# Second attention of a two-layer gated cross-attention block: scores and maxima by row halves, products by column halves, in blocks

## The chip, the cores and the metric

The kernel runs on all 8 cores of one Trainium2 chip. Each core takes 256 of the 2048 query rows and all 1601 context rows, and writes its own 256 rows of the result; the cores exchange nothing. The metric is device time in microseconds (us) of the slowest core; less is better. Engines are called as in the profile: PE is TensorE's matmul stream, PEld its weight loads, DVE is VectorE, ACT ScalarE, POOL GpSimd, SP the engine that issues DMAs.

## The reference, cut to what matters

Two layers, each of a cross attention and a feed-forward part, all added to x through tanh gates. The change concerns the attention of the second layer (16 heads of 64, no bias, no positions), and in passing the weight of the first feed-forward part (`ffn_w` below).

```python
def _L1_xattn_ref(query, key, value, w_q, w_k, w_v, w_o):
    ...
    q = (query @ w_q).reshape(B, Q, HEADS, HEAD_DIM).transpose(0, 2, 1, 3)
    k = (key @ w_k).reshape(B, Kl, HEADS, HEAD_DIM).transpose(0, 2, 1, 3)
    v = (value @ w_v).reshape(B, Kl, HEADS, HEAD_DIM).transpose(0, 2, 1, 3)
    scores = jnp.einsum('bhqd,bhkd->bhqk', q, k) * scale
    attn = jax.nn.softmax(scores, axis=-1)
    out = jnp.einsum('bhqk,bhkd->bhqd', attn, v)
    out = out.transpose(0, 2, 1, 3).reshape(B, Q, HEADS * HEAD_DIM)
    return out @ w_o
...
x = x + jnp.tanh(g_xattn[0]) * _L0_xattn_ref(_layernorm(x, axis=-1), ctx_1024, ...)
x = x + jnp.tanh(g_ffn[0]) * _L0_ffn_ref(_layernorm(x, axis=-1), L0_ffn_weight, L0_ffn_bias)
x = x + jnp.tanh(g_xattn[1]) * _L1_xattn_ref(_layernorm(x, axis=-1), ctx_1024, ctx_1024, ...)
x = x + jnp.tanh(g_ffn[1]) * _L1_ffn_ref(_layernorm(x, axis=-1), L1_ffn_router_w, L1_ffn_w1, L1_ffn_w2)
```

The last part is a mixture of 8 experts, the best two of each row.

## The kernel before

The order on every engine is written out by hand; engines meet by semaphores alone. After a start (context, keys and values of the first attention) come the first attention in 4 iterations, a bridge (first feed-forward part, and projections of the second attention for its first three head pairs), the second attention in 8 iterations n of one head pair each, and the experts.

**An iteration of the second attention** has 13 units u (key tiles of 128, the last of 65). PE does `score` for a unit, then what the unit has beside it, then on odd units `weigh` for two units (three units at the head of the next iteration are taken over from the one before). Beside the units stand: `chunk` (L1255 on), 16 per iteration, raw scores of the next head pair in pieces of 128 queries by 400 keys, whose row maxima DVE takes (`chunk_max`, L871); the fills of head pair n + 2 for n of 1 to 5 (`FSLOTS`), nine steps: `queries1`, four times `keys1`, four times `values1`; `turn_maxima` at u = 11, `denominators` at 3 and `output` at 8, both for n - 1.

**Layouts.** fp32 accuracy is made of fp16 high and low parts. Of a head pair, head j's high keys lie in rows 64j to 64j + 63 of `KAB[s][:, 0, j]`, and a DMA of SP (`double_keys`) copies them to the other 64 rows; `QA` holds the high queries in one row half and the low ones in the other, so one product over 128 rows gives Kh·Qh + Kh·Ql (L1340). `KAB[s][:, 1, j]` holds low keys and a row of ones, `QB` high queries and the negated maximum: L1341 adds Kl·Qh minus the maximum. A unit is four such products of 256 columns into one of two banks (`SBANK`), which ACT exponentiates (L637). A chunk is one product over 128 rows (L1289), its banks alternate between two; the fills alternate between two others (`FBANK`). `split_product` (L1147) is the projections' inner loop, three products for each half of the contraction, `weigh` (L1361) two half-width products per unit, one per head, in fp32.

**Evacuation.** Since the two heads' keys go to different planes, ACT takes each key chunk in two copies of 64 rows (L571), DVE its low part in two operations (L852); queries are two copies, two more into `QB`, and two subtractions. For the third head pair POOL makes three of the low parts from copies (`keys1_copy`, L496). POOL also clears the slots (`clear_slot`) and adds up the exponentials for the denominators (L509), except in the last iteration, where DVE does (`add_last`, L956).

**Experts' weights** are loaded one expert ahead by SP, split into high (ACT, L647) and low (DVE, L943, twice per iteration at u = 11 and 12).

## Time and profile before

| | |
|---|---|
| median of 3 runs | 425.65 us (425.65 to 425.96) |
| the profiled execution | 425.55 us, of which 423.6 us is the span on its slowest core (core 5) |
| spans of the 8 cores | 421.8 to 423.6 us |
| busy share of the span | PE 94%, PEld 60%, DVE 75%, ACT 60%, POOL 38% |
| chain that ended last | PE 75%, DVE 12%, ACT 5%, issue 4%, DMA 3% |

The share of a busy engine is an average over stages. A matmul's end is modelled, so a busy PE need not be PE at its peak: what a product costs is read from the distance between the starts of two products that follow each other. PEclk is the granted clock of TensorE, 1.00 being the higher of its two levels.

### The profile page before, as it was taken

The page shows a single profiled execution, that of the slowest core. Times are in us where ns is not written, and L with a number is a line of the kernel's source. Part 1 is how long each engine was busy: PE and PEld are TensorE (multiplying, and loading weights), DVE is VectorE, ACT ScalarE, POOL GpSimd, SP SyncE. Part 2 cuts the span into 40 slices and gives each one's busy share as a digit, 9 for nine tenths or more (in the row PEclk, how much of TensorE's full clock was granted, in tenths as well). Part 3 has the DMA queues.
Part 4 walks back from the last instruction along what each step waited for, and adds up shares of the span by engine and source line. Part 5 has one row for each costly group of instructions (what it writes and reads, how often), then busy time and mean ns, then how long its engine had stood idle before and what let it go on. Part 6 is the DMA issues. An engine that isn't in the chain of part 4 may idle for free.

```text
span 423.6 us, 8737 instructions; the slowest of 8 cores (421.8 to 423.6 us)
## 1 busy us (share of the span) xinstructions
PE 399.6 (94%) x3422; PEld 256.2 (60%) x3422; DVE 315.9 (75%) x607; ACT 254.4 (60%) x477; POOL 162.1 (38%) x156
## 2 busy tenths in 40 slices
PE   5988999999999997899999999999999988999997
PEld 5566544444343775555675766757657544588886
DVE  4798798949755778877978889788797889566443
ACT  3664777575788346666756668575775556216442
POOL 1321210079900400458654655537555682000000
PEclk9899999999999999999999999999999999899999
DMA  7958930000000105102113121131111600000000
GB/s 182 207 107 215 271 105 2 2 1 3 2 2 0 40 2 137 42 2 74 31 36 101 39 60 43 40 100 40 51 50 40 171 29 2 2 0 2 2 2 26
DMA packets 14618, 23.93 MB, mean 56 GB/s; under 512 B 1211, under 2 KB 9788, under 8 KB 14564
## 3 DMA queue, kind: packets, MB, share of 16 engines
q1 hardware_dynamic: 14161, 23.09, 20.6%
q8 instruction: 27, 0.44, 0.4%
q10 hardware_dynamic: 416, 0.28, 0.3%
q14 instruction: 14, 0.11, 0.1%
HBM read 17.37 MB, written 0.26 MB: 42 GB/s over the span
## 4 chain that ended last, share of the span: by engine, by line
PE 75%; DVE 12%; ACT 5%; issue 4%; DMA 3%; SPq 0%; POOL 0%; ACTq 0%; DVEq 0%; POOLq 0%
PE bank L1147 24%; PE bank L1361 16%; PE bank L1340 6%; DVE MX L871 6%; PE bank L1341 5%; PE bank L1289 5%; PE bank L1332 3%; ACT PB L637 3%; PE bank L1282 3%; PE bank L1391 3%; DMA U<-ctx_t 2%; PE bank L1138 2%; PE bank L1224 1%; PE bank L1185 1%; PE bank L1326 1%
## 5 line engine op out<-in xcount | busy, mean ns | idle before, releaser
L871 DVE TENSOR_REDUCE MX<-bank 128x1 f32<-128x400 f32 (+1 forms) x256 | 133.3, 565 | 44.7 <-PE bank L1289 30.0
L637 ACT ACTIVATE PB<-bank 128x512 f32<-128x512 f32 (+1 forms) x208 | 120.6, 595 | 61.7 <-PE bank L1341 36.0
L509 POOL TENSOR_TENSOR ACC<-ACC,PB 128x512 f32<-128x512 f32 (+1 forms) x77 | 105.8, 1375 | 68.9 <-ACT PB L637 33.4
L1361 PE MATMUL bank<-PB,U 128*32 128x256 f32 (+2 forms) x520 | 48.0, 391 | 0.1
L1361 PE MATMUL bank<-PB,R 128*64 128x256 f32 (+1 forms) x312 | 43.4, 397 | 0.0
L1340 PE MATMUL bank<-QA,R 128*128 128x256 f16 (+1 forms) x156 | 38.9, 278 | 0.2 <-ACT PB L637 0.2
L1341 PE MATMUL bank<-QB,R 128*128 128x256 f16 (+1 forms) x156 | 38.4, 274 | 0.0
L1147 PE MATMUL bank<-W1H,CTL 128*128 128x128 f16 (+1 forms) x208 | 36.3, 219 | 0.0
L1147 PE MATMUL bank<-W1H,CTH 128*128 128x128 f16 (+1 forms) x208 | 36.3, 219 | 0.0
L1147 PE MATMUL bank<-W1L,CTH 128*128 128x128 f16 (+1 forms) x208 | 36.3, 219 | 0.0
L852 DVE SCALAR_TENSOR_TENSOR R<-bank,R 64x400 f16<-64x400 f32 (+1 forms) x48 | 27.6, 575 | 8.6 <-ACT R L571 7.3
L1282 PE MATMUL bank<-U 109*128 109x400 f16 (+2 forms) x128 | 32.6, 314 | 0.7 <-DVE MX L871 0.5
L1332 PE MATMUL bank<-U 109*128 109x512 f16 (+1 forms) x88 | 32.1, 386 | 0.4
L894 DVE RECIPROCAL REC<-bank 128x64 f32<-128x64 f32 x48 | 24.8, 537 | 10.1 <-PE bank L1371 8.9
L1289 PE MATMUL bank<-R,QA 128*128 128x401 f16 (+1 forms) x96 | 28.9, 335 | 2.5 <-DVE QA L863 1.0
L571 ACT ACTIVATE R<-bank 64x400 f16<-64x400 f32 (+1 forms) x48 | 24.0, 500 | 7.2 <-PE bank L1147 6.1
L1361 PEld LDWEIGHTS bank<-PB,R 128*64 128x64 f32 (+1 forms) x312 | 19.1, 138 | 15.0 <-issue 7.2
L748 ACT ACTIVATE PB<-bank 128x512 f32<-128x512 f32 (+1 forms) x32 | 17.0, 605 | 17.7 <-PE bank L1147 17.7
L1340 PEld LDWEIGHTS bank<-QA,R 128*128 128x128 f16 (+1 forms) x156 | 15.4, 99 | 18.7 <-issue 13.1
L1361 PEld LDWEIGHTS bank<-PB,U 128*32 128x32 f32 (+2 forms) x520 | 14.5, 113 | 19.8 <-issue 13.5
L588 ACT ACTIVATE R<-bank 128x512 f32<-128x512 f32 (+1 forms) x24 | 12.1, 514 | 20.8 <-PE bank L1147 20.8
L451 POOL TENSOR_SCALAR U<-ACC 96x512 f16<-96x512 f32 x6 | 3.8, 636 | 52.8 <-ACT ACC L530 52.8
(194 smaller groups left out, 801.3 us busy)
## 6 DMA issues: line engine op xcount, KB each, us to landing
S<-w SPq DMA_DIRECT2D x14, 512.0 KB, 5.5
R<-R SPq DMA_DIRECT2D x12, 200.1 KB, 3.0
U<-W1H SPq DMA_DIRECT2D x6, 200.1 KB, 4.2
U<-ctx_t SPq DMA_DIRECT2D x3, 400.0 KB, 9.2
R<-wk SPq DMA_DIRECT2D x1, 1024.0 KB, 9.2
R<-wv SPq DMA_DIRECT2D x1, 1024.0 KB, 11.7
WQ<-wq SPq DMA_DIRECT2D x1, 1024.0 KB, 14.4
WO<-wo SPq DMA_DIRECT2D x1, 1024.0 KB, 16.8
```

What stands on the lines that cost most here:

```text
L509: nc.gpsimd.tensor_tensor(out=ACC[0:kr, n % 2, :], in0=ACC[0:kr, n % 2, :], in1=PB[0:kr, s % PR, :], op=ALU.add).then_inc(p_added, 1)
L637: nc.scalar.activation(PB[0:kr, s % PR, :], SBANK[s % 2][0:kr, :], ACT.Exp, scale=L.scale).then_inc(exp_done[l], 1)
L852: nc.vector.scalar_tensor_tensor(out=KAB[s][rows, 1, j, c0:c0 + w], in0=bank[rows, 0:w], scalar=1 / WSCALE, in1=KAB[s][rows, 0, j, c0:c0 + ...
L871: nc.vector.tensor_reduce(MX[:, i, qt, ch:ch + 1], MBANK[l][c % len(MBANK[l])][:, 0:w], axis=AX.X, op=ALU.max).then_inc(mx_reduced[l], 1)
L894: nc.vector.reciprocal(REC[:, at], EBANK[:, at]).then_inc(rec_done[l], 1)
L1147: last = mm(o, lhs[x](k), rhs[y](k), start=i == 0, stop=i == len(steps) - 1)
L1282: last = mm(o[:, after:w], QP[0:TERMS, p, at], KP[0:TERMS, p, c0 + after:c0 + w], start=True, stop=True)
L1289: last = mm(o[:, 0:w], QA[:, s, at], KAB[s][:, 0, j, c0:c0 + w], start=True, stop=True)
L1332: last = mm(o[0:kr, :], KP[0:TERMS, p, kt], QP[0:TERMS, p, :], start=True, stop=True)
L1340: mm(o[0:kr, cols], KAB[r][:, 0, j, kt], QA[:, r, cols], start=True, stop=False)
L1341: last = mm(o[0:kr, cols], KAB[r][:, 1, j, kt], QB[:, r, cols], start=False, stop=True)
L1361: last = mm(OBANK[rows, 0:TC], v, PB[0:kr, s % PR, TC * j:TC * j + TC], start=t == 0, stop=t == KT - 1)
```

## The change

It rewrites the second attention on every engine.

- **Scores by row halves.** `KH` and `KL` hold the high and low keys of both heads, head j in rows 64j on; `QH`, `QL` the queries, `MROW` the negated maxima and `ONEROW` a row of ones, all alike. `score_step(s)` issues four products over 64 rows (Kh·Qh, Kh·Ql, Kl·Qh, ones·max) for head 0 of unit s, and alternately the same four for head 1 of unit s - 1, so the two go to different banks; there are three banks (`SBANK1`). Head 1 waits for `first_head`, the end of head 0's last product in the step before.
- **Maxima by row halves.** `chunk_pair` issues the same piece of both heads, each over 64 rows, of the high parts alone; 8 pairs per iteration.
- **Column halves.** For the fills, `keys1`, `values1` (but for the last tile of 65 keys), `queries1`, and also `output`, each product of 128 output rows becomes two of 64 (`halves_product`); `turn_maxima` gets 64 wide.
- **Blocks.** The 13 units are 7 blocks (1, then six of 2). A block has its score steps, with a pair of maxima between them or behind them, then everything by column halves: `turn_maxima`, `denominators` or `output`, `weigh` for the units that the block before completed, then the fills. Maxima and fills share three banks in one order (`shared`); each use waits until the use three before it has been evacuated (`free_shared`).
- **Evacuation.** One ACT copy and one DVE operation of 128 rows per key chunk, one each per query; the `QB` copies, the doubling DMAs, the slots' clearing and POOL's low parts go. Three low parts of the third head pair go to DVE, two of them among the first maxima (`LOWS_AMONG`).
- **Order of ACT and DVE** by blocks; the experts' low parts come both in the last block.
- **Elsewhere.** The load of `ffn_w` goes to another place and behind `v0_mm`, the last on SP before the experts.

```diff
-        QA = sb("QA", [P, RING, 2 * TC], F16)
-        QB = sb("QB", [P, RING, 2 * TC], F16)
+        QH = sb("QH", [P, RING, TC], F16)
+        QL = sb("QL", [P, RING, TC], F16)
+        MROW = sb("MROW", [P, RING, TC], F16)
+        ONEROW = sb("ONEROW", [P, P], F16)
...
-        FBANK = (BANK[2], BANK[6])
+        SHARED = BANK[0:3]
+        FIRST_M = [BANK[0], BANK[1], BANK[7]]
         SBANK = BANK[3:5]
+        SBANK1 = [BANK[3], BANK[4], BANK[6]]
...
+        BLOCKS = [range(0, 1)] + [range(u, u + 2) for u in range(1, KT, 2)]
+        FILLS = [(0, 1), (2, 3), (4,), (5,), (), (6,), (7, 8)]
+        BETWEEN_STEPS = [(), (1,), (2,), (3,), (4,), (6,), ()]
+        AFTER_STEPS = [(0,), (), (), (), (5,), (7,), ()]
...
+        LOWS_AMONG = {3: 1, 9: 2}
...
-            load(FW[:, :, :], a["ffn_w"].rearrange("(i p) e -> p i e", p=P), fw_loaded)
             load(WQ1[:, :, :], ...)
             load(WO1[:, :, :], ...)
-            def double_keys(p):
...
+            sp.wait_ge(v0_mm, KT)
+            load(FW[:, :, :], a["ffn_w"].rearrange("(i p) e -> p i e", p=P), fw_loaded)
...
-                for j in range(2):
-                    rows = slice(64 * j, 64 * j + 64)
-                    nc.scalar.activation(KAB[s][rows, 0, j, c0:c0 + w], bank[rows, 0:w], ACT.Copy,
-                                         scale=1 / WSCALE).then_inc(kv_hi, 1)
+                nc.scalar.activation(KH[p % RING][:, c0:c0 + w], fill_bank(p, c)[:, 0:w], ACT.Copy,
+                                     scale=1 / WSCALE).then_inc(kv_hi, 1)
...
+            def attention1():
+                for n in range(L1.iters):
+                    for b in range(len(BLOCKS)):
...
+                        if n and b == 3:
+                            reciprocal_piece(1, n - 1, 2)
+                        for k in (*max_pairs(n, BETWEEN_STEPS, b), *max_pairs(n, AFTER_STEPS, b)):
+                            chunk_max(1, n + 1, 2 * k)
+                            chunk_max(1, n + 1, 2 * k + 1)
+                        if n and b == 2:
+                            for i in range(2):
+                                reciprocal_piece(1, n - 1, i)
+                        if n and b == 3:
+                            reciprocal_piece(1, n - 1, 3)
+                            divide(1, n - 1)
...
+                        for e, i in split_low(n, b):
+                            expert_low(e, i)
...
+            def halves_product(o, lhs, rhs):
+
+                steps = [(k, x, y) for k in range(KC) for x, y in PARTS]
+                for i, (k, x, y) in enumerate(steps):
+                    for h in range(2):
+                        half = slice(64 * h, 64 * h + 64)
+                        last = mm(o(half), lhs[x](k, half), rhs[y](k), start=i == 0, stop=i == len(steps) - 1)
+                return last
...
+            def free_shared(*use):
+
+                at = turn_of[use] - len(SHARED)
...
+                kind, n, i = shared[at]
+                if kind == "m":
+                    pe.wait_ge(mx_reduced[1], L1.chunks * n + i + 1)
+                elif i == 0:
+                    pe.wait_ge(q1_lo, n + 1)
+                elif i <= NCH:
+                    pe.wait_ge(kv_lo, NCH * n + i)
                 else:
+                    pe.wait_ge(kv_vout, NCH * n + i - NCH)
...
+            def chunk_pair(n, k):
...
+                for c in (2 * k, 2 * k + 1):
+                    j, qt, ch = chunk_of(1, n, c)
+                    c0, w = CHUNKS[ch]
+                    rows = slice(64 * j, 64 * j + 64)
+                    mm(max_bank(1, n, c)[:, 0:w], QH[rows, r, P * qt:P * qt + P], KH[r][rows, c0:c0 + w],
+                       start=True, stop=True).then_inc(mx_scored[1], 1)
...
+            def score_step(s):
+
+                parts = [(j, s - j) for j in range(2) if 0 <= s - j < L1.iters * KT]
+                if s < L1.iters * KT:
+                    n, u = divmod(s, KT)
+                    if s >= 3:
+
+                        pe.wait_ge(exp_done[1], s - 2)
...
+                for part in range(4):
+                    for j, v in parts:
...
+                        keys_, queries = ((KH[r][rows, kt], QH[rows, r, :]), (KH[r][rows, kt], QL[rows, r, :]),
+                                          (KL[r][rows, kt], QH[rows, r, :]), (ONEROW[rows, 0:kr], MROW[rows, r, :]))[part]
+                        if (j, part) == (1, 0):
+                            pe.wait_ge(first_head, v + 1)
+                        last = mm(SBANK1[v % 3][0:kr, TC * j:TC * j + TC], keys_, queries, start=part == 0, stop=part == 3)
+                        if part == 3:
+                            last.then_inc((first_head, scored[1])[j], 1)
...
+            def attention1():
+                for n in range(L1.iters):
+                    for b, units in enumerate(BLOCKS):
+                        for u in units:
...
+                            if u > units[0]:
+                                for k in max_pairs(n, BETWEEN_STEPS, b):
+                                    chunk_pair(n + 1, k)
+                            score_step(n * KT + u)
+                        for k in max_pairs(n, AFTER_STEPS, b):
+                            chunk_pair(n + 1, k)
+                        if b == len(BLOCKS) - 1 and n + 1 < L1.iters:
+                            turn_maxima(1, n + 1)
+                        if n and b == 2:
+                            denominators(1, n - 1)
+                        if n and b == 4:
+                            output(1, n - 1)
+                        for v in weighed1(n, b):
+                            weigh(1, v)
+                        for step in fill_steps(n, b):
+                            free_shared("f", n + 2, step)
...
```

## Rows read from the trace of the kernel before

**Rows 1.** Windows by stage, core 5: length; busy (count) per engine; PEclk; DMA.
```profile
core 5: us, PE busy (x) PEld busy (x) DVE busy (x) ACT busy (x) POOL busy (x), PEclk, DMA share, GB/s
168.25:178.16 9.91, 8.62 (x67) 5.34 (x66) 9.69 (x21) 7.00 (x16) 5.34 (x6) 1.00 0.23 61
178.16:195.00 16.84, 15.34 (x111) 8.65 (x111) 12.01 (x22) 11.29 (x20) 10.13 (x8) 1.00 0.01 2
...
221.87:248.68 26.81, 26.81 (x240) 17.84 (x238) 21.95 (x37) 17.90 (x35) 14.97 (x12) 1.00 0.19 56
...
329.10:349.15 20.05, 18.61 (x133) 10.15 (x132) 16.17 (x26) 11.55 (x21) 14.67 (x12) 1.00 0.39 105
349.15:369.25 20.10, 17.90 (x125) 9.99 (x125) 16.05 (x22) 9.13 (x17) 3.31 (x2) 0.92 0.00 1
```

**Rows 2.** Timeline of PE, third iteration: weigh, score, chunk, keys; start, length.
```profile
229.86 0.34 PE L1289 MATMUL bank<-R,QA 128*128 128x400 f16 x1
230.14 1.08 PE L1361 MATMUL bank<-PB,U 128*64 128x256 f32 x8
231.15 0.28 PE L1340 MATMUL bank<-QA,U 128*128 128x256 f16 x1
...
231.60 0.33 PE L1289 MATMUL bank<-R,QA 128*128 128x400 f16 x1
231.77 0.33 PE L1147 MATMUL bank<-CTH,W1H 128*128 128x400 f16 x1
```

**Rows 3.** Timeline of PE, same iteration: values (24 products), output, chunk.
```profile
236.93 0.22 PE L1147 MATMUL bank<-W1H,CTH 128*128 128x128 f16 x1
...
238.21 0.22 PE L1147 MATMUL bank<-W1H,CTL 128*128 128x128 f16 x1
...
239.82 1.04 PE L1391 MATMUL bank<-WO,OO 128*128 128x256 f32 x4
240.70 0.50 PE L1289 MATMUL bank<-R,QA 128*128 128x400 f16 x2
```

**Rows 4.** Timeline of PE after the attention: identity products, router.
```profile
373.03 3.73 PE L1138 MATMUL bank<-IDF 128*128 128x128 f32 x32
...
379.02 0.45 PE L1147 MATMUL bank<-RTP,Z 128*128 128x8 f16 x12
379.32 0.27 PE L1147 MATMUL bank<-Z,U 128*128 128x256 f16 x1
```

**Rows 5.** Timelines of PE and DVE, iteration 0: chunks and their maxima.
```profile
180.02 0.82 PE L1289 MATMUL bank<-R,QA 128*128 128x400 f16 x2 [0.48 <-DVE MX L871]
...
186.13 0.33 PE L1289 MATMUL bank<-R,QA 128*128 128x401 f16 x1
...
179.39 2.07 DVE L871 TENSOR_REDUCE MX<-bank 128x1 f32<-128x401 f32 x4 [1.23 <-PE bank L1289]
...
186.50 1.66 DVE L871 TENSOR_REDUCE MX<-bank 128x1 f32<-128x401 f32 x3 [1.15 <-PE bank L1289]
```

**Rows 6.** The page's costliest groups: busy us, mean ns | idle before.
```profile
L871 DVE TENSOR_REDUCE MX<-bank 128x1 f32<-128x400 f32 (+1 forms) x256 | 133.3, 565 | 44.7 <-PE bank L1289 30.0
...
L852 DVE SCALAR_TENSOR_TENSOR R<-bank,R 64x400 f16<-64x400 f32 (+1 forms) x48 | 27.6, 575 | 8.6 <-ACT R L571 7.3
```

**Rows 7.** Timelines of DVE and PE around the last two iterations.
```profile
347.10 4.38 DVE L943 SCALAR_TENSOR_TENSOR W1H<-S,W1H 128x1024 f16<-128x1024 f32 x2
351.40 3.42 DVE L943 SCALAR_TENSOR_TENSOR W1L<-U,W1L 128x1024 f16<-128x1024 f32 x2
...
355.88 0.69 DVE L956 TENSOR_TENSOR ACC<-ACC,PB 128x512 f32<-128x512 f32 x1 [0.46 <-ACT PB L637]
...
360.99 1.64 PE L1391 MATMUL bank<-WO,OO 128*128 128x256 f32 x4 [2.14 <-DVE OO L901]
```

**Rows 8.** Timeline of ACT, end of the first attention.
```profile
137.14 1.02 ACT L571 ACTIVATE R<-bank 64x400 f16<-64x400 f32 x2
138.18 1.08 ACT L637 ACTIVATE PB<-bank 65x512 f32<-65x512 f32 x2
```

More of the change, by code:

```diff
@@ L1216, in values1 @@
                     at = P * (t - VTILES[i][0])
[L1217 to L1218 removed]
+                    if p >= AHEAD and kr == P:
+                        last = halves_product(lambda half: bank[half, at:at + P],
+                                              [lambda k, half, X_=X_: X_[:, k, t * P + half.start:t * P + half.stop] for X_ in (CTH, CTL)],
+                                              [lambda k, W=W: W[:, 1, k, cols] for W in (W1H, W1L)])
+                    else:
+                        last = split_product(bank[0:kr, at:at + P], [lambda k, X_=X_: X_[:, k, t * P:t * P + kr] for X_ in (CTH, CTL)],
+                                             [lambda k, W=W: W[:, 1, k, cols] for W in (W1H, W1L)])
@@ L1248, in chunk, with queries1 @@
-            def chunk(l, n, c):
-                L = LS[l]
-                i, qt, ch = chunk_of(l, n, c)
+            def queries1(p, part=None):
+                for k in range(KC) if part is None else (part,):
+                    if p >= AHEAD:
+                        for h in range(2):
+                            last = mm(query_bank(p)[64 * h:64 * h + 64, 0:TC], WQ1[:, k, p * P + 64 * h:p * P + 64 * h + 64], YT[:, k, :],
+                                      start=k == 0, stop=k == KC - 1)
+                    else:
+                        last = mm(query_bank(p)[:, 0:TC], WQ1[:, k, p * P:p * P + P], YT[:, k, :], start=k == 0, stop=k == KC - 1)
+                if part in (None, KC - 1):
+                    last.then_inc(q1_mm, 1)
@@ L1342, in score @@
-                last.then_inc(scored[l], 1)
+                    pe.wait_ge(exp_done[0], s - 1)
+                if t == 0:
+                    pe.wait_ge(m_row[0], 2 * n + jp + 1)
+                o = SBANK[s % 2]
+                p = 2 * n + jp
+                if t < CROSS // P:
+                    for block in range(2 * NT):
+                        j, cols = block // NT, slice(P * block, P * block + P)
+                        own = block % NT == t
+                        last = mm(o[:, cols], KP[0:TERMS, p, kt], QP[0:TERMS, p, cols], start=True, stop=not own)
+                        if own:
+                            last = mm(o[:, cols], IDP[:, p, :], XTAB[:, t, j, :], start=False, stop=j > 0)
+                        if own and j == 0:
+                            last = mm(o[:, cols], IDP[:, p, :], XTAB[:, t, 2, :], start=False, stop=True)
+                else:
+                    last = mm(o[0:kr, :], KP[0:TERMS, p, kt], QP[0:TERMS, p, :], start=True, stop=True)
@@ new lines, in attention0 @@
+                        if n == L.iters - 1 and u in K1_SLOTS:
+                            if u == min(K1_SLOTS):
+                                pe.wait_ge(w1_low, 16)
+                            if K1_SLOTS[u] == 3:
+                                pe.wait_ge(kv_lo, 1)
+                            keys1(0, K1_SLOTS[u])
+                        for v in L.weighed(s):
+                            weigh(0, v)
+                for v in range(total - 2, total):
+                    weigh(0, v)
@@ L1518, in _ @@
             queries1(0)
-            pe.wait_ge(kv_lo, 2 * (2 * NCH))
+            pe.wait_ge(kv_lo, 2 * NCH)
             keys1(2, 1)
             pe.wait_ge(kv_vout, 9)
-            for c in range(L1.chunks):
-                chunk(1, 0, c)
-                if c < len(AMONG):
-                    kind, step, part = AMONG[c]
+            for k in range(L1.chunks // 2):
+                chunk_pair(0, k)
+                for kind, step, part in AMONG[2 * k:2 * k + 2]:
                     if kind == "k":
```

516 lines of the change are left out of this document (234 added, 282 removed).

## The prediction

> **What bounds the kernel now.** I read the windows by stage first, since the change touches one stage and a share of the whole span says little about it. The iterations of the second attention that carry fills (n = 1 to 5; one of five windows is shown, they differ by 0.07) take 26.81 each, and PE is busy in all of it, DVE in 21.95, ACT in 17.90; the first takes 16.84, the last two 20.05 and 20.10, where PE has 1.4 and 2.2 of idle time [rows 1]. So five iterations are bound by PE, and there only shorter PE work counts; three are bound by who waits for whom.
>
> PE's work is then read from the distances of starts in its timeline. A score product takes 0.11 (231.15 to 231.60, four), a chunk or a keys product 0.17 [rows 2], a values product 0.056 (236.93 to 238.21, 23 steps), an fp32 product of 256 columns 0.22 (output, four from 239.82 to 240.70) [rows 3]. Eight half-width fp32 products of `weigh` take 1.01 (230.14 to 231.15), four of 0.22 and 0.13 more: two halves run side by side. The first starts 0.28 behind a chunk that takes 0.17 otherwise [rows 2]. So one visit to half width costs 0.11 + 0.13, about 0.25, beside its products. An iteration with fills: scores 52 × 0.11 = 5.7, chunks 16 × 0.17 = 2.7, keys 24 × 0.17 = 4.1, values 78 × 0.056 = 4.4, queries and output 8 × 0.22 = 1.8, weigh 26 × 0.22 = 5.7, denominators 0.4, turned maxima 0.1, eight visits 2.0. That makes 26.9 against the 26.81 of the window [rows 1], so nothing large is missing.
>
> **The change, iterations 1 to 5.**
> - Scores: two heads of 64 rows side by side, 4 products each instead of 4 of 128 rows in all, so 52 pairs for 52 products. No row shows row halves. Ends: 0.11 a pair, as column halves behave [rows 2], and 0.22, one after the other (+5.7 per iteration). I take 0.11, being nearest in kind.
> - Maxima: 8 pairs for 16 products, -1.4 (at the other end 0).
> - Visits: seven instead of eight (denominators go into a block's visit), -0.25. The values' tile of 65 keys stays at full width inside the last one: one change more, +0.1.
> - Values by column halves: 72 pairs. Ends: 0.056 a pair, and 0.11 if the halves go one after the other, +3.9. For the low end speak weigh's halves [rows 2], and that a product with its load of weights comes every 0.025 in the router (twelve from 379.02 to 379.32), so two in 0.056 can be issued. An fp32 identity product of 128 columns comes every 0.11 (32 in 3.73) [rows 4], twice the 0.056 of its fp16 sister, as its columns alone ask for: fp32 loads hide there with no room to spare. I take 0.060, +0.3. Keys have 0.17 a pair, above the 0.11 of the bad end: nothing, and queries and output as well.
> - A rule speaks against this part: the Trainium skill, TensorEngine Tiling (Array Packing), Restrictions and Gotchas, says that column tiling turns off the fast load of weights. By its page TensorE: Matmul & The Clock Gate, LDWEIGHTS, 64 columns then load in some 53 ns, an estimate; if the two loads of a pair followed each other, a pair would take 0.11 and the kernel 437. No run here shows a half-width fp16 load yet.
> - Three shared banks. Pairs 4 and 5, and 6 and 7, stand one step apart, and the later one needs the bank of the earlier one's first maximum. DVE starts 0.37 after a chunk's start (186.13, 186.50), a maximum takes 0.565 [rows 6], PE follows 0.06 later (179.39 + 0.565, then 180.02) [rows 5]: 1.0 in all. Between lie a pair and a step, 0.17 + 0.44. PE stands 0.4, twice: +0.8. Everything behind on PE waits with it. Other uses are a `weigh` (1.0) or more apart, and I cost them at nothing; if that cover goes, a fill waits for a copy and a low part, about 0.5 + 0.6 [rows 6, 8].
> - `first_head`: head 1's first product waits for head 0's last one of the step before, which ends 0.28 after its start [rows 2]; with the 0.06 of above 0.34, where head 1 would come 0.11 later, or 0.28 with a pair of maxima between. Lost: 0.23 in the last block, 0.06 in five: +0.5. Both waits' ends: 0, and twice the price.
> - DVE loses four low parts of 0.575 [rows 6] and ACT four copies of 0.5 [rows 8]. Neither bounds here [rows 1]: nothing. POOL's sums and the doubling DMAs likewise; with the DMAs SP loses its waits for keys, and only experts' loads stand behind them, which wait for DVE anyway.
>
> Sum: 26.81 - 1.4 - 0.25 + 0.1 + 0.3 + 0.8 + 0.5 = 26.9, no change in five iterations. Ends without serial row halves: 25.3 and 31.8.
>
> **The other stages.**
> - Iteration 0: scores 5.7, maxima 1.4, turned 0.1, ten units of weigh 4.4, five visits 1.25, waits of above 1.3, and 1.3 for the first three pairs, which have no weigh between them (each waits 1.0 for a bank, and the first for the third queries' low part): 15.4 for 16.84, -1.4.
> - Iteration 6: scores 5.7, weigh 5.7, maxima 1.4, output, denominators and turned maxima 1.4, seven visits 1.75, waits 1.3, and 0.3 because ACT copies the turned maxima behind two exponentials (1.1 [rows 8]) with no fill to cover it: 17.5. The same items of now come to 17.6, and 2.4 of 20.05 are waits [rows 1]. -2.5.
> - Iteration 7: `output` waited 2.14 for the divide, behind four experts' operations of DVE (4.38 and 3.42) and five adds that begin with the one at 355.88; its products then took 1.64 instead of 1.04, and PEclk is 0.92 [rows 1, 3, 7]. In the new order two adds of 0.69 stand ahead of the divide, not five, so some 0.6 of the wait remains. Scores 5.8, sixteen units of weigh 7.0, output and denominators 1.3, eight visits 2.0, `first_head` 1.4, wait 0.6: 18.1, for 20.10; I take -1.9, and 0 as the other end, should PE stand as long.
> - Before the attention: DVE is busy in 9.69 of 9.91 while it takes the first 16 maxima [rows 1]. Ahead of them four low parts of 0.575 less make 2.3 of DVE work, of which I take 1.5 off the start, as PE and ACT have their own part in it; two low parts of 0.575 among them give 1.15 back: -0.4, ends -1.5 and +1 (a pair of maxima and its neighbours on PE take 0.17 + 0.25 + 0.7, DVE needs 2 × 0.53). The third low part and the queries' go behind the maxima, where DVE had room.
> - First attention's last iteration: each of four key chunks takes ACT one copy of 0.5 less; the last delays the exponentials that end it [rows 8]: -0.5, ends -1 and 0. The `ffn_w` load passes two loads on SP and a wait; its reader comes an attention later, and behind it stand only experts' loads, which wait longer. Slots' clearing and the smaller zeroing on POOL: nothing.
>
> The sum: 5 × 0.1 - 1.4 - 2.5 - 1.9 - 0.4 - 0.5 = -6.2. The profiled execution took 425.55 (423.6 of span and 1.95 around it), 0.1 below the median of 425.65. So 425.55 - 6.2 = 419.3.
>
> **Rivals.**
> - Values' halves don't hide their loads (slower): at 0.11 a pair 72 × 0.05 × 5 = +18, so 437. It decides from where a pair takes 0.08: 0.02 × 360 pairs eat the gain. For it: nothing in the trace has two half-width products in so short a time. Against it stand weigh's halves and the router [rows 2, 4]. Chance 0.15.
> - The row halves don't do what they say, wholly or in part: every 0.01 that a pair takes more than 0.11 costs 52 × 8 × 0.01 = 4.2. Serial, with no gain on maxima, 419 + 46 + 11 = 476; only row halves that were never run together here speak for it. Chance 0.07. The Trainium skill, TensorE: Matmul & The Clock Gate, Part 3: Packing small matmuls, has four row tiles in 3.07 of the ideal 4; a pair would take 0.14 by that, an estimate, and the kernel some 432, which no run here shows yet.
> - Waits weigh more: PE, in order, stands at each block's fills or scores for one more evacuation. One of 1.0 per iteration makes +5: 424. For it speaks that three banks now serve what four did; against it that DVE and ACT have 5 and 9 of 26.8 to spare [rows 1]. Chance 0.15.
> - Waits weigh less (loads of weights and semaphores overlap what I added up): 25.6 per iteration, 5 × 1.3 less: 413, chance 0.11.
>
> **How the numbers follow.** My forecast, 419.3 with 415 to 423 as its own range, has 0.52. A run of this kernel tells 0.2% (0.85) from no change. Faster: 0.52 + 0.11 + 0.04 of the third rival = 0.67; same 0.07; slower 0.26. The range leaves out the serial row halves and the upper half of the first rival: 411 to 433.
>
> **What would show it.** The two heads' score products should start as pairs, 0.11 from pair to pair; chunks as pairs of 0.17; values' pairs near 0.06. A fill iteration should take 26 to 27, the last two 17.5 and 18.1. PE should stand some 0.4 ahead of pairs 5 and 7, and `output` in the last iteration under 1. I am wrong if pairs start one after the other, if values take over 0.08 a pair, or if the fill iterations move by more than 1.

## The result and the profile after

Runs of both kernels on one chip gave 422.57 us (421.34 to 423.49) for the changed kernel and 425.96 us (425.65 to 427.14) for the one before: a ratio of 0.991, 95% interval 0.9885 to 0.9941. The profiled execution took 423.23 us, 421.4 of it the span of the slowest core.

In the profiled executions the spans of the cores lay within 1.8 us of each other before and lie 4.8 apart now; in the other executions on record, two slow ones of the kernel before left out, it is 1.7 to 4.5 before and 3.2 to 4.7 now. The view by cores, span and mean granted clock, of the changed kernel:

```profile
core 2: 421.4 us, clock 0.980
...
core 4: 416.6 us, clock 0.990
core 5: 416.8 us, clock 0.990
```

Core 5, which the rows of before show, went from 423.6 to 416.8, 6.8 less; the metric, the slowest core, lost 3.4. The attention's iterations that carry fills are alike on all cores to 0.01. The difference arises before them: core 2 begins the attention at 179.79 and core 5 at 175.96. Core 2 had a granted clock of 0.83 and 0.91 in its first two stretches of 20 us, where core 5 had 0.91 and 0.95 (windows of both); that nothing else delayed it was not tried.

The 6.8 is not all the change's work. Before, core 5 met a stretch at the lower clock in its last iteration, as cores 2 and 7 did; on the other five that iteration took 18.45 to 18.57, and not the 20.10 of [rows 1]. Its window on core 4 of the kernel before, with the clock at 1.00 where [rows 1] have 0.92 for core 5:

```profile
348.98:367.45 18.47, 16.27 (x125) 9.33 (x125) 16.05 (x22) 9.12 (x17) 3.31 (x2) 1.00 0.01 1
```

So some 1.6 of core 5's 6.8 are the end of that stretch. The cores that began the attention early and kept their clock in the last iteration took 421.8 to 421.9 before (1, 4 and 6) and 416.6 to 416.9 after (4, 5 and 7): there the change is worth about 5.0, where the metric gained 3.4. All that follows is core 5 unless another is named.

Its windows by stage, in the columns of [rows 1]: the end of the bridge, iterations 0, 2, 6 and 7 of the second attention.

```profile
166.00:175.96 9.96, 7.97 (x63) 4.53 (x61) 9.49 (x22) 3.02 (x7) 0.00 (x0) 1.00 0.01 2
175.96:192.90 16.94, 15.36 (x159) 9.00 (x159) 11.97 (x21) 10.07 (x17) 10.37 (x8) 0.90 0.01 2
...
219.55:246.19 26.64, 26.11 (x394) 18.06 (x392) 17.83 (x31) 14.74 (x28) 14.57 (x12) 1.00 0.16 42
...
326.13:343.71 17.58, 16.77 (x189) 9.84 (x187) 14.86 (x26) 12.09 (x22) 13.24 (x11) 1.00 0.39 117
343.71:362.61 18.90, 17.97 (x185) 9.90 (x185) 16.97 (x21) 9.72 (x17) 4.88 (x3) 1.00 0.01 2
```

Against [rows 1]: start of the attention 178.16 to 175.96, iteration 0 16.84 to 16.94, the five with fills 26.81 to 26.65, iteration 6 20.05 to 17.58, iteration 7 20.10 to 18.90 (18.5 to 18.9, so longer, on the cores whose clock had stayed). PE, busy in all of a fill iteration before, now stands 0.53 in it. DVE's work there fell from 21.95 to 17.83, ACT's from 17.90 to 14.74.

The timeline of PE in iteration 2 answers to [rows 2, 3]: a pair of maxima, `weigh`, keys, a score step of four pairs, values by halves (24 pairs from 232.79), and the pairs 5 and 7 of the maxima.

```profile
219.99 0.35 PE L1327 MATMUL bank<-R,QH 64*128 64x401 f16 x2
220.27 1.08 PE L1415 MATMUL bank<-PB,R 128*64 128x256 f32 x8
...
222.73 0.34 PE L1162 MATMUL bank<-CTL,W1H 128*64 128x401 f16 x2
222.90 0.34 PE L1162 MATMUL bank<-CTH,W1L 128*64 128x401 f16 x2
223.17 0.28 PE L1394 MATMUL bank<-QH,U 64*128 64x256 f16 x2
...
223.51 0.27 PE L1394 MATMUL bank<-MROW,ONEROW 64*128 64x256 f16 x2
223.62 0.33 PE L1327 MATMUL bank<-R,QH 64*128 64x400 f16 x2
223.79 0.33 PE L1394 MATMUL bank<-QH,U 64*128 64x256 f16 x2
...
232.79 0.23 PE L1162 MATMUL bank<-W1H,CTH 128*64 128x128 f16 x2
...
234.08 0.23 PE L1162 MATMUL bank<-W1H,CTL 128*64 128x128 f16 x2
...
234.85 0.33 PE L1394 MATMUL bank<-QH,U 64*128 64x256 f16 x2
...
235.77 0.34 PE L1327 MATMUL bank<-R,QH 64*128 64x400 f16 x2 [0.26 <-DVE MX L852]
...
239.46 0.35 PE L1327 MATMUL bank<-R,QH 64*128 64x400 f16 x2 [0.26 <-DVE MX L852]
...
242.54 0.50 PE L1394 MATMUL bank<-QH,U 64*65 64x256 f16 x2
242.76 0.39 PE L1394 MATMUL bank<-QL,U 64*65 64x256 f16 x2
242.90 0.36 PE L1394 MATMUL bank<-QH,U 64*65 64x256 f16 x2
```

All halves go as pairs (x2). Four score pairs take 223.62 - 223.17 = 0.45, 0.11 each; a pair of maxima takes 0.17, a pair of keys 0.17, and 23 steps of values 1.29, 0.056 each. From the second step's first pair (234.85) to maxima pair 5 it takes 0.92 where four pairs want 0.45: PE stands some 0.47 there, and again at pair 7. In the last block, where a step follows a step directly, the wait on `first_head` takes 0.14 (0.22 and 0.14 from 242.54 on, for 0.11 each); behind a pair of maxima the next step comes after 0.17 (223.62 to 223.79), so nothing is lost there.

Two places lost what the sum had expected, the first iteration and the last. At the attention's start PE waits for the first maxima (DVE is busy in 9.49 of 9.96), then, behind the first score step, for the third queries' low part, and then its pairs come at twice their distance until 180.5. The timeline of PE:

```profile
174.66 0.30 PE L1342 MATMUL bank<-IDH,MS 128*64 128x128 f16 x2 [1.34 <-DVE MS L868]
...
177.33 0.52 PE L1327 MATMUL bank<-R,QH 64*128 64x401 f16 x2 [0.77 <-DVE QL L845]
177.62 0.44 PE L1394 MATMUL bank<-QH,R 64*128 64x256 f16 x2
177.83 0.44 PE L1394 MATMUL bank<-QL,R 64*128 64x256 f16 x2
...
180.72 0.38 PE L1394 MATMUL bank<-QH,R 64*128 64x256 f16 x2
180.83 0.38 PE L1394 MATMUL bank<-QL,R 64*128 64x256 f16 x2
```

The distances 0.21 and 0.11 belong to the lower level (1.2 GHz) and the higher (2.4). Every core has this stretch: 3.4 us on cores 3 to 7 (iteration 0 of 16.9 to 17.0), 6.8 on cores 0 to 2 (17.6 to 17.7). In the last iteration PE waits for GpSimd's sum ahead of the denominators, and 0.21 ahead of `output`, where it was 2.14 in [rows 7]. Its timeline there:

```profile
349.02 0.65 PE L1429 MATMUL bank<-ACC,ONES 128*64 128x256 f32 x4 [0.68 <-POOL ACC L515]
...
354.17 1.08 PE L1450 MATMUL bank<-WO,OO 128*64 128x256 f32 x8 [0.21 <-DVE OO L882]
```

### The profile page after: what moved, and what is told of

Read it like the earlier page. It is cut to its first block, busy times and chain, and to the rows that moved or that the text cites. A ratio compares the mean times of both kernels' runs of the same rounds, so it can differ in the third digit from the quotient of the medians.

```text
span 421.4 us, 10519 instructions; the slowest of 8 cores (416.6 to 421.4 us)
## 1 busy us (share of the span) xinstructions
PE 396.8 (94%) x4366; PEld 257.6 (61%) x4366; DVE 290.9 (69%) x573; ACT 228.4 (54%) x418; POOL 143.3 (34%) x144
## 4 chain that ended last, share of the span: by engine, by line
PE 74%; DVE 14%; issue 4%; ACT 3%; DMA 3%; POOL 0%; SPq 0%; ACTq 0%; DVEq 0%
PE bank L1153 16%; PE bank L1415 15%; PE bank L1394 11%; PE bank L1162 10%; DVE MX L852 6%; PE bank L1327 4%; PE bank L1368 3%; PE bank L1307 3%; ACT PB L622 2%; DMA U<-ctx_t 2%; PE bank L1450 2%; PE bank L1144 2%; DMA U<-W1H 1%; DVE REC L875 1%; PE bank L1200 1%
## 5 line engine op out<-in xcount | busy, mean ns | idle before, releaser
L1394 PE MATMUL bank<-QH,R 64*128 64x256 f16 (+1 forms) x312 | 45.7, 281 | 0.6 <-issue 0.6
L1394 PEld LDWEIGHTS bank<-QH,R 64*128 64x128 f16 (+1 forms) x312 | 20.9, 96 | 20.3 <-issue 9.3
L1394 PE MATMUL bank<-MROW,ONEROW 64*128 64x256 f16 (+1 forms) x208 | 32.9, 275 | 0.0
L458 POOL TENSOR_TENSOR RS<-VE,ROOT 128x2 f32<-128x2 f32 x4 | 3.4, 848 | 78.2 <-DVE VE L759 78.2
L839 DVE SCALAR_TENSOR_TENSOR R<-bank,R 128x400 f16<-128x400 f32 (+1 forms) x24 | 13.8, 577 | 21.7 <-ACT R L571 21.7
L1415 PEld LDWEIGHTS bank<-PB,R 128*64 128x64 f32 (+1 forms) x312 | 20.8, 136 | 11.5 <-issue 5.5
L1415 PEld LDWEIGHTS bank<-PB,U 128*32 128x32 f32 (+2 forms) x520 | 15.4, 113 | 18.4 <-issue 11.7
L739 ACT ACTIVATE PB<-bank 128x512 f32<-128x512 f32 (+1 forms) x32 | 16.9, 604 | 17.7 <-PE bank L1153 17.7
L1394 PE MATMUL bank<-QL,R 64*128 64x256 f16 (+1 forms) x156 | 25.9, 279 | 0.0
L571 ACT ACTIVATE R<-bank 128x400 f16<-128x400 f32 (+1 forms) x24 | 12.2, 507 | 19.3 <-PE bank L1162 14.6
L1368 PEld LDWEIGHTS bank<-U 109*128 109x128 f16 (+1 forms) x88 | 8.3, 97 | 21.4 <-ACT PB L622 14.5
L1162 PE MATMUL bank<-W1H,CTH 128*64 128x128 f16 x240 | 21.3, 219 | 0.0
```

What stands on the lines that cost most here:

```text
L739: nc.scalar.activation(to[:, half], BANK[i % 4][:, :], ACT.Gelu, scale=1 / WSCALE).then_inc(done, 1)
L1162: last = mm(o(half), lhs[x](k, half), rhs[y](k), start=i == 0, stop=i == len(steps) - 1)
L1368: last = mm(o[0:kr, :], KP[0:TERMS, p, kt], QP[0:TERMS, p, :], start=True, stop=True)
L1394: last = mm(SBANK1[v % 3][0:kr, TC * j:TC * j + TC], keys_, queries, start=part == 0, stop=part == 3)
L1415: last = mm(OBANK[rows, 0:TC], v, PB[0:kr, s % PR, TC * j:TC * j + TC], start=t == 0, stop=t == KT - 1)
```

## The experiments

Single executions differ by some us in when the attention begins. Where no ratio is given, kernels are therefore compared by the lengths of their iterations; those with fills repeat on all cores of a run to 0.02.

**The stretch at the lower clock, filled.** `keep_clock` issues identity products into a bank nobody reads.

```diff
+                if k >= 6:
+                    pe.wait_ge(kv_lo, 2 * NCH + 2)
+                    keep_clock(BANK[3], 4)
                 chunk_pair(0, k)
...
+            keep_clock(BANK[3], 10)
             turn_maxima(1, 0)
...
+                        if (n, b) == (0, 0):
+                            keep_clock(BANK[4], 6)
```

> The changed kernel with identity products (0.11 each, fp32, 128 columns) in the gaps where TensorE waits around the start of the second attention: four ahead of each of the last two of the first pairs of maxima, ten ahead of the first turned maxima, six behind the first score step. Theory A: the half-clock stretch at about 177 (3.4 us on cores 3 to 7, 6.8 on cores 0 to 2) follows from an engine that had stood for most of the microseconds before it; then it is gone on all cores, iteration 0 falls from 16.9 to about 15.3 (17.7 to 15.3 on cores 0 to 2), and the kernel from 422.6 to about 420.5. Theory B: the stretch comes from outside this core's TensorE; then it stays, iteration 0 stays at 16.9 to 17.7, and the kernel at 422.6 or up to 1 above for the added products.

Measured: 422.97, ratio 0.991 (0.9878 to 0.9943), no gain. The stretch is gone on all eight cores, but iteration 0 takes 16.75, and the attention starts later, at 178 to 182. The expectation had the price wrong: four products left eight records and took 0.98 (their start to that of the next maxima, 171.34 to 172.32), so an fp32 product is two passes of 0.11 ([rows 4] list passes), and 2.4 us of filling stood in a gap of 1.3. So half of it, and less (2, 2, 4 and 2 products):

> The changed kernel with fewer of the same identity products than before, since each turned out to be two passes, 0.22 in all: two ahead of each of the last two first pairs of maxima, four ahead of the first turned maxima, two behind the first score step, so that they fit into gaps of 0.5, 0.5, 1.3 and 0.8. Theory A (the half-clock stretch follows from a TensorE that had stood, and only the products' own length had eaten the gain): no stretch at the attention's start on any core, start not later than in the changed kernel, iteration 0 at 15.2 to 15.7, kernel at 420 to 421. Rival (the filling must be as dense as it was): the stretch comes back on some cores, iteration 0 at 16.7 to 17.7 there.

Measured: no stretch on any core, iteration 0 at 16.03 to 16.08 on all eight, and 420.27 in one execution. Theory A holds for the stretch, in that filling took it away on all eight cores, not for the size of iteration 0, which was to be 15.2 to 15.7; and the start is not earlier (176.14 for 175.64, least delayed core of each). The windows of 173 to 180 in the changed kernel, then with the fewer products:

```profile
173.00:176.00 3.00, 1.66 (x9) 0.94 (x10) 2.61 (x8) 0.75 (x3) 0.00 (x0) 1.00 0.00 0
176.00:180.00 4.00, 3.23 (x28) 1.87 (x29) 2.38 (x5) 0.99 (x3) 0.00 (x0) 0.63 0.01 4
```
```profile
173.00:176.00 3.00, 2.73 (x24) 2.06 (x24) 2.69 (x7) 0.44 (x2) 0.00 (x0) 1.00 0.00 0
176.00:180.00 4.00, 3.53 (x29) 2.29 (x31) 2.37 (x7) 1.68 (x4) 0.00 (x0) 1.00 0.01 4
```

PE busy in 1.66 of 3.00 ahead of it, and the clock fell to 0.63 in the mean; busy in 2.73, it stayed. The stretch costs 16.94 - 16.05 = 0.9 on core 5 and 1.6 on cores 0 to 2. A run below bears out the 16.05: with values at full width the order up to iteration 1 is unchanged, and its core 5, alone of the eight, had no stretch and took 16.04.

**The wait itself.** The third queries go into the gap of 1.34, and the first pair, which doesn't use their bank, no longer waits for them.

```diff
-            turn_maxima(1, 0)
             pe.wait_ge(kv_lo, 2 * NCH + 3)
             queries1(2)
+            turn_maxima(1, 0)
...
                 if at < 0:
+                    if at < -1:
+                        return
                     pe.wait_ge(q1_hi, AHEAD)
```

> The changed kernel with the third head pair's queries projected ahead of the first turned maxima (in a gap of 1.3) instead of behind them, and the first pair of maxima of the next head pair no longer waiting for the low part of these queries, whose bank it doesn't use. Theory A1: TensorE loses the gap of 0.77 behind the first score step, the first pair comes at about 176.4 instead of 177.33; the half-clock stretch stays, since the gaps ahead of it are not filled on balance: iteration 0 by 0.5 to 0.8 shorter (16.2), kernel 422.0. Theory A2: that gap was what let the clock fall: the stretch goes as well, iteration 0 at about 15, kernel 420.3. Theory B (waits hide one another): the wait only moves to the next pair of maxima, which VectorE takes after the same low part: iteration 0 within 0.2 of 16.9.

Measured: 419.64, ratio 0.983 (0.9797 to 0.9862); iteration 0 at 15.10 on all cores, with no stretch at the lower clock. Theory A2 came true. The wait is worth 16.05 - 15.10 = 0.95, the stretch the rest.

**Values at full width.**

```diff
-                    if p >= AHEAD and kr == P:
+                    if False:
                         last = halves_product(lambda half: bank[half, at:at + P],
```

> One part undone: the values' projections of the fills at full width (24 products of 128 columns each) instead of in column halves. Theory A: halves hide their loads of weights (0.056 a pair), so the products take the same time, and two of the three values' fills gain one more change of tiling, at about 0.11 each: iterations 1 to 5 at 26.85 instead of 26.65, kernel +1. Rival (the halves cost more than full width, as the prediction's 0.060 a pair had it): 72 products at 0.004 less outweigh the changes: 26.4 to 26.6, kernel -0.3 to -1.

Measured: 26.91 per iteration (26.85 in the first with fills), 0.26 more, and 422.99 in one execution; the rival fell. In PE's timeline of this kernel the products take the same time; the change of tiling ahead of them is new: from `weigh` to the first value 1.02, for 0.91 with halves.

```profile
231.94 1.08 PE L1415 MATMUL bank<-PB,U 128*64 128x256 f32 x8
232.96 0.23 PE L1153 MATMUL bank<-W1H,CTH 128*128 128x128 f16 x1
...
234.25 0.22 PE L1153 MATMUL bank<-W1H,CTL 128*128 128x128 f16 x1
```

**One head's products, then the other's.**

```diff
-                for part in range(4):
-                    for j, v in parts:
+                for j, v in reversed(parts):
+                    for part in range(4):
```

> One part undone: in a score step the four products of one head, then the four of the other, instead of alternating. Theory A: two row halves run side by side only where neighbours in the queue differ in their half; then a step takes 0.87 instead of 0.44 but for one overlap of 0.1 where the heads meet: about +0.33 times 13 per iteration, +4.3 each, iterations 1 to 5 at 31, kernel at 455 to 468. Theory B: the engine runs ahead within its queue and pairs them whatever their order: 26.65 each, kernel 422.6.

Measured: 27.34 per iteration, 0.69 more, and 426.46 in one execution: far from the 31 of theory A, and not quite B. The timeline of PE in this kernel shows why: head 1's products (65 columns of keys here) come first in the program, all four, yet head 0's first starts 0.02 behind head 1's first and ahead of its second.

```profile
251.10 0.29 PE L1394 MATMUL bank<-QH,U 64*65 64x256 f16 x1
251.12 0.28 PE L1394 MATMUL bank<-QH,R 64*128 64x256 f16 x1
251.24 0.27 PE L1394 MATMUL bank<-QL,U 64*65 64x256 f16 x1
251.24 0.27 PE L1394 MATMUL bank<-QL,R 64*128 64x256 f16 x1
```

A step still takes 0.45. What was lost lies behind a pair of maxima (0.36 to the next step for 0.17). That head 1's wait on `first_head` now stands at the front of the step is the likely reason; it was not tried by itself.

**Pairs of maxima further apart.** Pairs 4 and 6 go ahead of their block's first step.

```diff
-        BETWEEN_STEPS = [(), (1,), (2,), (3,), (4,), (6,), ()]
+        BEFORE_STEPS = [(), (), (), (), (4,), (6,), ()]
+        BETWEEN_STEPS = [(), (1,), (2,), (3,), (), (), ()]
```

> The changed kernel with pairs 4 and 6 of the maxima ahead of the first score step of their block instead of between its two steps, so that pairs 5 and 7 stand two steps behind them, not one. Theory A (a bank's turn of about 1.0 from chunk to free bank sets these waits): the two waits of some 0.33 fall to 0.1 or less each, and the step that now follows a step directly pays 0.07 more for the wait on the first head: iterations 1 to 5 at 26.65 - 0.66 + 0.2 + 0.14 = 26.3, kernel -1.5 to -2.5. Rival (the wait is for VectorE's whole queue, not for the turn of the bank): it stays, and the iterations stay at 26.65 to 26.8.

Measured: 26.11 per iteration, 0.54 less, and PE is busy in all of it; iteration 6 takes 17.27. Iteration 7 grew to 19.39: PE now comes sooner and waits 1.45 for GpSimd's sum, for 0.68. The one execution took 419.96.

**Denominators and output a block later in the last iteration.**

```diff
-                        if n and b == 2:
+                        if n and b == 2 + (n == L1.iters - 1):
                             denominators(1, n - 1)
-                        if n and b == 4:
+                        if n and b == 4 + (n == L1.iters - 1):
                             output(1, n - 1)
```

> The changed kernel with the denominators and the output product of the last but one head pair one block later in the last iteration (blocks 3 and 5 for 2 and 4), on TensorE and VectorE alike. Theory A: the wait of 0.68 ahead of the denominators is for GpSimd's last sum (it ends at 348.88, the product comes 0.1 later) and falls away, with the 0.28 ahead of the output product: iteration 7 at 17.9 to 18.2 instead of 18.90. Rival: the reciprocals and the divide only move behind VectorE's last sums and the wait returns at the end: 18.7 to 19.2.

Measured: iteration 7 at 18.09 for 18.90, and 420.49 in one execution; theory A.

**Evacuation by 64 rows, as before.**

```diff
-                nc.scalar.activation(KH[p % RING][:, c0:c0 + w], fill_bank(p, c)[:, 0:w], ACT.Copy,
-                                     scale=1 / WSCALE).then_inc(kv_hi, 1)
+                for rows in (slice(0, 64), slice(64, 128)):
+                    last = nc.scalar.activation(KH[p % RING][rows, c0:c0 + w], fill_bank(p, c)[rows, 0:w], ACT.Copy,
+                                                scale=1 / WSCALE)
+                last.then_inc(kv_hi, 1)
```
The low parts on VectorE go the same way.

> One part undone: every key chunk of the second attention is evacuated in two copies of 64 rows on ScalarE and two operations of 64 rows on VectorE, as before the change, instead of one each. Theory A (the evacuation is what brought the attention's start forward): start of the second attention 1.5 to 3 later (core 5 from 175.96 to about 178), iterations 1 to 5 within 0.1 of 26.65, since neither engine bounds there; kernel +2 to +3. Rival (the start came forward because TensorE needs fewer chunk products, and evacuation is hidden): start within 0.5, kernel within 1.

Measured: 435.75, where the kernel before took 427.44 on the same chip: without this part the change is a loss. The fill iterations take 28.58, 1.94 more, and the attention starts 3.5 later (179.17 for 175.64, least delayed core of each). Neither theory had the iterations right. The timeline of PE in iteration 2 of this kernel, and that of DVE:

```profile
231.21 0.65 PE L1420 MATMUL bank<-PB,R 65*64 65x256 f32 x4
232.38 0.36 PE L1167 MATMUL bank<-CTH,W1H 128*64 128x400 f16 x2 [0.52 <-DVE R L842]
...
235.99 0.35 PE L1332 MATMUL bank<-R,QH 64*128 64x400 f16 x2 [0.84 <-DVE R L842]
```
```profile
231.16 1.16 DVE L842 SCALAR_TENSOR_TENSOR R<-bank,R 64x401 f16<-64x401 f32 x2 [1.22 <-ACT R L572]
...
234.68 2.36 DVE L842 SCALAR_TENSOR_TENSOR R<-bank,R 64x400 f16<-64x400 f32 x4 [1.27 <-ACT R L572]
```

DVE has 20.3 of 28.6 busy, ACT 16.8: neither is full. But a fill's bank comes free only after ACT's copies and DVE's low parts, 1.0 and 1.2 for one chunk, and the second keys chunk and the next pair of maxima need it sooner.

**The first pair of maxima a block early.** Pair 0 of head pair n + 2 goes between the two steps of iteration n's last block, so only pair 7 follows another one step behind.

```diff
-            return plan[b] if n + 1 < L1.iters else ()
+                      ((), (n + 1, 2), (n + 1, 3), (n + 1, 4), (n + 1, 5), (n + 1, 6), (n + 2, 0))][n > 0]
...
+                      ((n + 1, 1), (), (), (), (), (n + 1, 7), ())][n > 0]
```

> The changed kernel with the first pair of maxima of a head pair one block earlier, between the two score steps of the last block of the iteration before, so that the rest spread and only pair 7 follows another one step behind. Theory A: one bank wait of 0.33 goes in each of the iterations 1 to 6, and the direct neighbourhood of two steps in the last block (0.11) goes too: iterations 1 to 5 at 26.2 to 26.3, kernel -2 to -2.7. Rival (the early pair delays VectorE's maximum and the turned maxima of the next head pair, on which the next iteration's first score waits): the gain is taken back at the iteration's end, 26.6 to 26.9.

Measured: 26.04 in iterations 2 to 5, 0.61 less, but 26.65 to 27.16 in iteration 1, 38.4 to 41.4 in the last two together for 36.5, and 424.30 in the one execution. On six cores the last takes 20.1 to 21.9; on cores 2 and 7 it stays at 18.91, and iteration 6 takes 20.85 and 22.47. On core 3 of this kernel, a row of PE's timeline and one of its windows, and on core 7 a row of PE's timeline in iteration 6:

```profile
350.12 1.12 PE L1437 MATMUL bank<-ACC,ONES 128*64 128x256 f32 x4 [2.41 <-POOL ACC L521]
```
```profile
350.00:355.00 5.00, 4.88 (x34) 2.71 (x36) 4.64 (x9) 1.18 (x2) 0.00 (x0) 0.66 0.00 0
```
```profile
338.01 0.28 PE L1402 MATMUL bank<-QH,R 64*128 64x256 f16 x2 [3.58 <-ACT PB L628]
```

What PE won in iterations 2 to 5 it lost in the last two: on core 3 waiting 2.41 for GpSimd's sum, with a stretch at the lower clock behind it (0.66), on core 7 waiting 3.58 for ACT's exponentials. What holds up ACT shows further below.

**Together.** The second, the fifth and the sixth edit (first pair, pairs apart, last iteration later):

> Three edits together that each gained alone: third queries ahead of the first turned maxima and the first pair free of their wait, pairs 4 and 6 ahead of their blocks' steps, and the last iteration's denominators and output one block later. If the gains add up: iteration 0 at 14.6 to 15.1, iterations 1 to 5 at 26.11, iteration 6 at 17.3, iteration 7 at 18.1: 419.6 - 2.7 - 0.3 - 0.8 - 0.4 = 415.4. Rival (shorter iterations leave GpSimd's sums behind, as iteration 7 showed where it grew to 19.39): iteration 7 at 18.6, kernel at 416.

Measured: 415.30, ratio 0.9748 (0.972 to 0.9777), with 26.11, 17.27 and 18.26, and iteration 0 at 14.57 on six cores and 16.05 on two, on which the lower clock came back. The gains add up, but for 0.16 in iteration 7 and the two slow iterations 0. With the early pair from iteration 1 on besides:

> The same, and from iteration 1 on the first pair of maxima of the next but one head pair in the last block between its two steps, so that one two-step distance is left. If the gains add up: iterations 1 and 2 at 25.9 to 26.1, 3 to 5 at 25.75 (26.04 less the 0.27 of the remaining bank wait), kernel 1 to 1.5 below the version without it: 414.2. Rival (VectorE's maxima then stand behind the experts' low parts in the next iteration and a fill waits 1.1 for its bank, as in iteration 1 where this was tried alone): iterations at 26.1 to 26.8, no gain.

Measured: 417.12 (0.9794, 0.9767 to 0.9822), 1.8 more in the median, though the two intervals just overlap. Iterations 2 to 5 take the 25.77 expected, but iteration 6 takes 17.1 to 20.6, by the core, and iteration 7 18.3 to 19.4. From the timelines of ACT and of PE on core 6 of this kernel:

```profile
330.15 1.06 ACT L639 ACTIVATE W1H<-S 128x1024 f16<-128x1024 f32 x1 [3.47 <-DMA S<-w]
```
```profile
331.74 0.28 PE L1406 MATMUL bank<-QH,R 64*128 64x256 f16 x2 [2.04 <-ACT PB L629]
```

ACT waits 3.47 for the load of an expert, and the exponentials that PE needs stand behind it. The load waited for DVE's experts' low parts, and these for the early pair's maxima. So the low parts go into the last two blocks, and that expert's copies one block later:

```diff
-            return [(e, i) for e, n_, blocks in [(e, e, (2, 4)) for e in range(NEXP - 1)] ...
+            return [(e, i) for e, n_, blocks in [(e, e, (2, 4) if e < NEXP - 2 else (3, 5)) for e in range(NEXP - 1)] ...
...
-            return [(e, i) for e, n_, blocks in [(e, e, (6, 6)) for e in range(NEXP - 1)] ...
+            return [(e, i) for e, n_, blocks in [(e, e, (5, 6)) for e in range(NEXP - 1)] ...
```

> The version with the early pair, with the experts' low parts of VectorE in the last two blocks (one each) instead of both in the last, and the copies of expert 6 on ScalarE in blocks 3 and 5 for 2 and 4. Theory A: the load of expert 6 was issued late (322.9 for 318.6 on core 6) since VectorE did the low parts behind the early pair of maxima, and ScalarE, at that expert's copy with the exponentials queued behind it, stood 3.5; then iteration 6 falls from 17.1 to 20.6 over the cores to 17.1 on all, and the kernel to 1 to 1.5 below the version without the early pair, 414. Rival (the low part in front of the early pair's maxima holds up the bank that a fill needs): iterations 2 to 5 at 26.0 to 26.5, kernel 415 to 417.

Measured: 414.43 (413.6 to 414.79), ratio 0.9726 (0.9706 to 0.9746), the lowest median of all. Its windows on core 6, of an iteration with fills, iteration 6 and iteration 7:

```profile
271.52:297.29 25.77, 25.77 (x395) 17.98 (x394) 17.71 (x31) 14.74 (x28) 15.61 (x12) 1.00 0.13 43
323.06:340.23 17.17, 16.42 (x186) 9.67 (x185) 14.36 (x24) 11.86 (x22) 13.13 (x11) 1.00 0.39 124
340.23:358.34 18.11, 17.91 (x185) 9.78 (x185) 16.38 (x21) 9.72 (x17) 5.51 (x3) 1.00 0.01 2
```

Iteration 6 is 17.16 or 17.17 on all eight cores. By the lengths of the iterations this version is 1.6 ahead of the one without the early pair (0.34 in each of four, 0.1 in iteration 6, 0.16 in the last). Between the two medians lie 0.9, and their intervals overlap, so the times themselves don't show it.

## Why the prediction was right, and where not

419.3 was forecast, 422.57 came: faster, inside the range, 3.3 above the forecast, a little over half of the gain that was forecast. That core 5's own 6.8 is near the -6.2 of the sum is luck: the fill iterations and the start did better than forecast, iterations 0 and 7 worse, and 1.6 is a stretch at the lower clock that five of the eight cores never had.

- **Halves side by side: right.** 0.11 a score pair and 0.056 a values pair sink the first two rivals. The Trainium skill's rule (TensorEngine Tiling (Array Packing), Restrictions and Gotchas) that column tiling turns off the fast load of weights brought no price here: values came at 0.056 by halves and at 0.056 by full width. Nor does the 0.14 a score pair appear that was worked out from TensorE: Matmul & The Clock Gate, Part 3: Packing small matmuls, also of the Trainium skill: the trace has 0.11. One reading was wrong without harm: the 32 of [rows 4] are passes, two to a product, so an fp32 product of 128 columns takes some 0.22, four times its fp16 sister and not twice; the sums counted passes throughout.
- **Iterations 1 to 5: 26.9 forecast, 26.65 measured.** Two terms were too large: the values' 0.060 (at 0.056, 72 pairs make 0.3 less) and `first_head`, 0.14 for 0.5. The bank waits were 0.47 each for the 0.4 forecast; the pairs moved apart brought 0.54 back, with the price of the move in it. These three would give 26.35, so 0.3 more was spent elsewhere, which no run splits up: the net is closer than its terms. Before, the five were 26.87 and four times 26.81, so they gained 0.9 in all where the sum had lost 0.5.
- **Evacuation, "neither bounds here: nothing": the net was right, its reason wrong.** The banks' cover, costed at nothing, exists only because the evacuation got shorter; taken back, it costs 1.94 per fill iteration. Busy shares of DVE and ACT don't show this; the turn of a bank does.
- **Iteration 0: -1.4 forecast, +0.1 measured.** This step failed, in two terms. The wait of the first pair for the third queries' low part was under-counted: with the clock at 1.00 the iteration takes 16.05, not 15.4. And the stretch at the lower clock, 0.9 to 1.6 more, was not in the sum: PE stood beside DVE's maxima, and with the gaps filled the stretch was gone.
- **Before the attention: -0.9 forecast, -2.2 on core 5.** The evacuation again: by 64 rows the start comes 3.5 later.
- **Iteration 6: -2.5 forecast, -2.47 measured**, with 17.5 and 17.58.
- **Iteration 7: -1.9 forecast, -1.2 measured on core 5, and +0.4 where the clock had stayed before.** This step failed too. The 20.10 came from a core whose row had a clock of 0.92: 1.6 of it was the price of that stretch, which five cores didn't pay and so couldn't win back. `output` waits 0.21 for the 0.6 forecast, but GpSimd's sums, costed at nothing, hold the denominators for 0.68. A block later, the iteration takes 18.09, near the sum's 18.1, though not term by term.
- **The metric.** Core 5's gain was taken for that of the slowest core. In the profiled executions the slowest core went from 423.6 to 421.4, only 2.2: core 2 begins the attention 3.8 later than core 5, with stretches at the lower clock in the first 40 us, and its iteration 0 takes 0.8 longer. There the change moves no more than the load of `ffn_w` and some clearing on GpSimd. Two cores began late before as well (0 and 3, at 179.6 and 179.8 for 177.8 to 178.3), but those with the late start were not those with the stretch in the last iteration, which kept the ends together. Whether the change has a part in the late starts was not tried.

## What to carry to other kernels

Cost a faster evacuation by the turn of a bank (product, copy, low part, next product) and not by its engine's idle time: where few banks are shared, it can be what the whole change stands on. Where a product stream gets shorter beside an engine that still bounds it, ask what the clock does in the gaps; the cheapest cure here was not filling but work that had to be done anyway, moved into the gap. And several gains in PE's time met the next queue, GpSimd's sums, then an expert's load behind DVE; so after each, look at the waits of the last iterations. Last, read a stage's row on more than one core, with its clock, before you count on winning what it shows: the 20.10 of the last iteration was 18.5 on most cores.

## What was not expected of the hardware

- Row halves find each other out of program order: with four products of head 1 ahead in the program, head 0's first starts 0.02 behind head 1's first. The Trainium skill, TensorE: Matmul & The Clock Gate, Part 3: Packing small matmuls, has the starts of products strictly in the program's order; here the trace differs, and decides.
- The granted clock fell behind a stretch with PE busy 1.66 of 3.00, on all eight cores. But with the third queries moved it stayed on all eight, though PE was hardly busier (4.22 of the 6.00 ahead of the attention, for 4.07), and in the combined versions it fell again on one or two. With values at full width it stayed on core 5, although the work ahead was the same to 0.01: PE was busy 1.64 of the last 3.00 there and in the changed kernel. What decides in between stays open. Two windows of core 5 with values at full width, ahead of the attention and iteration 0:

```profile
173.66:176.66 3.00, 1.64 (x8) 0.93 (x9) 2.65 (x8) 0.79 (x3) 0.00 (x0) 1.00 0.00 0
176.66:192.70 16.04, 14.16 (x159) 8.20 (x159) 11.97 (x21) 10.06 (x17) 10.28 (x8) 1.00 0.01 2
```

- A sum of GpSimd takes 1.27 or 2.06, as the view of its tile shows (least, median, most, in ns), and the long ones come beside DVE's experts' low parts:

```profile
L515 POOL TENSOR_TENSOR ACC<-ACC,PB x6: 1265/1668/2063, 338.1 to 346.8; 128x512 f32<-128x512 f32 x5, 65x512 f32<-65x512 f32 x1
```

DVE's operations stretch too, from 1.21 alone (349.35) to 2.28 beside the sums. The Trainium skill, SBUF — State Buffer, SBUF: two separate sides, has such operations lock a shared pair of ports for their whole length; the trace agrees in that both take longer. That no other cause plays a part was not tried.
